# Zero fills of two row arrays in 33 transfers, one in front of a pair of chunks, instead of two whole ones

**Profile.** The page is one execution under the profiler, slowest core; times in us unless marked ns, Lnnn a source line. Parts: engine busy times, 40 slices in busy tenths (PEclk is TensorE's granted clock), DMA queues, the critical chain, the costliest instruction groups (busy, mean ns, idle before and its releaser), DMA issues.

```text
span 713.0 us, 12668 instructions
## 1 busy us (share of the span) xinstructions
PE 634.7 (89%) x3603; PEld 343.6 (48%) x3607; DVE 483.3 (68%) x1515; ACT 369.0 (52%) x1008; POOL 254.3 (36%) x267
## 2 busy tenths in 40 slices
PE   6999999996889988999999988999878899778976
PEld 2664444542444433444444433454554576556654
DVE  7865875654753777787688886677684656674685
ACT  3445445453436455556545656645556646663550
POOL 5246222221142124523125423223521253662582
PEclk8999999999999999999999999999988999999997
DMA  8101239999460104179990000507222256641132
GB/s 303 44 1 46 89 120 376 378 387 376 140 234 11 28 15 113 49 265 349 349 341 31 31 0 1 203 1 126 59 60 61 75 149 135 169 150 53 52 105 82
DMA packets 90731, 99.05 MB, mean 139 GB/s; under 512 B 29982, under 2 KB 81278, under 8 KB 90238
## 3 DMA queue, kind: packets, MB, share of 16 engines
q10 hardware_dynamic: 45344, 46.40, 19.3%
q1 hardware_dynamic: 39950, 37.21, 17.5%
q0 software_dynamic: 5376, 14.69, 6.7%
HBM read 27.96 MB, written 64.03 MB: 129 GB/s over the span
## 4 chain that ended last, share of the span: by engine, by line
PE 23%; DVE 22%; issue 18%; ACT 13%; DMA 10%; POOL 7%; POOLq 1%; DVEq 0%; SPq 0%; ACTq 0%
DMA stage<-weights 9%; DVE zbuf L1699 8%; PE Y L697 6%; ACT RING L1270 5%; PE U L1017 3%; PE Y L804 3%; PE G L697 3%; POOL W L1890 3%; POOL hl L1840 2%; PE U L697 2%; PE Y L1052 2%; ACT scr L1229 2%; ACT hh L1240 2%; DVE scr L1716 2%; DVE scr L1711 1%
## 5 line engine op out<-in xcount | busy, mean ns | idle before, releaser
L1840 POOL TENSOR_TENSOR hl<-scr,hh 128x512 f16<-128x512 f32 (+2 forms) x100 | 117.6, 1176 | 315.5 <-ACT hh L1240 314.0
L1699 DVE TENSOR_TENSOR_SCAN zbuf<-gam,RING 128x32 f32<-128x32 f32 x512 | 156.2, 305 | 91.3 <-ACT RING L1270 90.6
L1270 ACT ACTIVATE RING<-zbuf 128x16 f32<-128x16 f32 x512 | 111.1, 217 | 179.5 <-DVE zbuf L1699 174.1
L697 PE MATMUL G<-xT,W 128*128 128x512 f16 (+2 forms) x600 | 148.2, 384 | 16.5 <-ACT scr L1229 11.6
L697 PE MATMUL U<-xT,W 128*128 128x512 f16 (+2 forms) x600 | 148.5, 384 | 0.0
L697 PE MATMUL Y<-hh,W 128*128 128x512 f16 x352 | 119.4, 380 | 21.4 <-POOL hl L1840 21.1
L697 PEld LDWEIGHTS G<-xT,W 128*128 128x128 f16 (+3 forms) x600 | 59.7, 102 | 83.9 <-ACT scr L1229 12.4
L697 PEld LDWEIGHTS U<-xT,W 128*128 128x128 f16 (+3 forms) x600 | 62.1, 104 | 70.4 <-issue 3.6
L1711 DVE TENSOR_TENSOR scr<-scr,U 128x512 f32<-128x512 f32 (+2 forms) x100 | 67.4, 674 | 41.2 <-PE U L697 25.8
L1240 ACT ACTIVATE hh<-scr 128x512 f16<-128x512 f32 (+2 forms) x100 | 61.8, 618 | 36.6 <-DVE scr L1716 29.4
L1229 ACT ACTIVATE scr<-G 128x512 f32<-128x512 f32 (+2 forms) x100 | 58.6, 586 | 35.3 <-PE G L697 34.9
(11 more groups left out here) (197 smaller groups left out, 820.9 us busy)
## 6 DMA issues: line engine op xcount, KB each, us to landing
xrows<-zeros ACTq DMA_DIRECT2D x1, 22656.0 KB, 81.8
yrows<-zeros ACTq DMA_DIRECT2D x1, 22656.0 KB, 69.8
stage<-weights SPq DMA_DIRECT2D x20, 384.0 KB
yrows<-scr POOLq DMA_DIRECT2D x48, 128.0 KB
stage<-weights SPq DMA_DIRECT2D x14, 256.0 KB
parked<-RING SPq DMA_DIRECT2D x1, 3520.0 KB, 10.9
W<-parked SPq DMA_DIRECT2D x1, 3520.0 KB, 11.3
RING<-weights SPq DMA_DIRECT2D x8, 384.0 KB, 8.6
```

Of the source, the lines that this page charges most:

```text
L697: last = nc.tensor.matmul(bank_, w(wp), act(ap), start=start and n == 0, stop=stop and n == count - 1)
L1270: nc.scalar.activation(RING[:, (t + 1) % RING_T, ::2], zbuf[:, 1::2], ACT.Tanh).then_inc(state_done, 1)
L1699: nc.vector.tensor_tensor_scan(zbuf[:, :], gam[:, :], RING[:, t % RING_T, :], 0.0, ALU.mult, ALU.add)\
L1840: nc.gpsimd.tensor_tensor(hl[rows, a, :], h32[a][rows, :], hh[rows, a, :], ALU.subtract)\
```

**Timings so far.**

| | us |
|---|---|
| median of 3 runs | 712.93 (711.63 to 714.12) |
| the profiled execution | 714.77 |
| its span, first to last instruction | 713.0 |
| PE busy | 634.7 (89%) |
| DVE busy | 483.3 (68%) |
| ACT busy | 369.0 (52%) |
| POOL busy | 254.3 (36%) |
| mean granted TensorE clock | 0.97 |
| moved by DMA | 99.05 MB, of it 46.40 MB on the queue of the fills |

**Task.**

```python
xn = _layernorm(x, axis=-1)
x = x + _L0_attn_ref(xn, ...) + _L0_ffn_ref(xn, ...)
xn = _layernorm(x, axis=-1)
x = x + _L1_attn_ref(xn, ...) + _L1_ffn_ref(xn, ...)
```

**Modification.** The fill of `xrows` becomes 18 transfers of 9 or 10 times 128 rows: eleven in front of the pairs 0 to 10 of phase 0, seven in front of pairs 3 to 9 of phase 1. The fill of `yrows` becomes 15 transfers of 11 or 12 times 128 rows: eleven in front of the pairs of phase 2, four in front of pairs 0 to 3 of phase 3. They are still issued on ACT's queue. In a pair they come behind what was already in the list, except that in phase 0 they stand ahead of the query and the spread, and in phases 1 to 3 ahead of the query, the spread and the split of the states. The waits for the fills count all parts. The bytes written are the same. ACT's loops over pairs of phase 0 fall apart into single pairs, as each has something in front of it.

```diff
--- before.py
+++ after.py
@@ -70,6 +70,7 @@
 TILES = 24
 REGION = E1 * CAP + TILES * P
 ROWS = P + len(GROUPS) * REGION
+FILL_PARTS = (18, 15)
 HF = FE // 2
 SHARED_ROWS = (120, 120, 112)
 assert (len(GROUPS[0]) * COLS * K1 + E1 * (P - 1)) // P < TILES and sum(SHARED_ROWS) == SHARED * FE
@@ -356,7 +357,8 @@
                     woven[k].append(("route", (i + 1, 0)))
                     front[k + 2].append(("cw_turn", (i + 1, C)))
                 front[0].append(("sorter", ()))
-                front[5].append(("fill", (0,)))
+                for k in range(PAIRS):
+                    front[k].append(("fill", (0, k)))
             else:
                 front[O_TURN].append(("o_turn", (j, own)))
                 front[SUM_COPY].append(("sum_copy", (phase - 1, other)))
@@ -376,9 +378,14 @@
                 front[RANK].append(("rank", (phase - 1, C)))
                 woven[RANK].append(("place", (phase - 1, 0)))
                 front[SCATTER].append(("scatter", (phase - 1, 0)))
+                if phase == 1:
+                    for k in range(FILL_PARTS[0] - PAIRS):
+                        front[3 + k].append(("fill", (0, PAIRS + k)))
+                for part in range(FILL_PARTS[1]):
+                    if part // PAIRS == phase - 2:
+                        front[part % PAIRS].append(("fill", (1, part)))
                 if phase == 2:
                     woven[TABLE].append(("table", (0, 0)))
-                    front[3].append(("fill", (1,)))
                 if phase > 1:
                     for b in range(1, BATCH):
                         front[b - 1].append(("scatter", (phase - 2, b)))
@@ -1181,12 +1188,13 @@
                     act.wait_ge(h_done, (phase - 1) * CH0)
                 nc.scalar.activation(spread_slot(phase), C[:, :], ACT.Copy).then_inc(spread_copied, 1)
 
-            def fill(n):
+            def fill(n, part):
 
                 rows, empty = ((xrows, zeros.bitcast(f16)), (yrows, zeros.bitcast(f32)))[n]
+                first, end = (ROWS // P * (part + more) // FILL_PARTS[n] for more in (0, 1))
                 act.wait_ge(zeros_made, 1)
-                nc.scalar.dma_start(rows.rearrange("(n p) d -> p n d", p=P),
-                                    empty[:, :].unsqueeze(1).broadcast_to([P, ROWS // P, rows.shape[1]]))\
+                nc.scalar.dma_start(rows[first * P:end * P, :].rearrange("(n p) d -> p n d", p=P),
+                                    empty[:, :].unsqueeze(1).broadcast_to([P, end - first, rows.shape[1]]))\
                   .then_inc(filled[n], 16)
 
             share = {"fill": fill, "spread": spread, "norm_turn": norm_turn, "exp": exp, "cw_turn": cw_turn, "query": query,
@@ -1869,7 +1877,7 @@
 
             def scatter(j, b):
 
-                pool.wait_ge(filled[0], 16)
+                pool.wait_ge(filled[0], 16 * FILL_PARTS[0])
                 pool.wait_ge(row_done, j + 1)
                 pool.wait_ge(xr_tail, 2 * (j + 1))
                 for k in range(K1):
@@ -1902,7 +1910,7 @@
             def store_tiles(r):
                 pool.wait_ge(tile_y, r + 1)
                 if r == 0:
-                    pool.wait_ge(filled[1], 16)
+                    pool.wait_ge(filled[1], 16 * FILL_PARTS[1])
                 at = 2 * (r % HALF_TILES)
                 for t in range(2):
                     row = pool.value_load(tile_row[0:1, r // HALF_TILES, at + t:at + t + 1], min_val=P, max_val=ROWS - P)
```

**Outcome.** The kernel now needs 1.4% less time.

The changed kernel takes 703.5 us (median of 5 runs, 702.5 to 704.4), the kernel before 714.1 on the same chip (5 runs): a ratio of 0.9862, with a 95% interval of 0.9833 to 0.9891. The profiled execution took 703.5 us around a span of 701.8. The gain, 1.4%, is clear of the scatter of the runs.

A forecast was written before the change was run, and what follows sets the result against it. The bound was the weight loads behind the x fill in pairs 0 to 2 of phase 1. Terms -11.9 + 0 + 0.5 + 2.0 = -9.4 us took the median from 712.9 to 703.5 us; range 698 to 711.

The forecast's parts named there:

- (a): First four pairs of phase 1: moving the x fill away from the first three frees their weight loads, 11.9 us saved.
- The ceiling: The most that freeing the first four pairs of phase 1 from the x fill could give: 13.8 us.
- (b): Phase 0: eleven x parts instead of half the fill cost 0, at most 3.9 us over eleven pairs.
- The 1 us left for piece 28: Wait for this weight piece still expected, as the part before pair 10 of phase 0 meets its load: 1 us.
- (c): Pairs 3 to 9 of phase 1: seven x parts, one delaying the park, cost 0.5 us, between 0 and 3.4.
- the second rival: Phase 1: the park is late, with the part before pair 3 still in flight: 4.7 us instead of 0.5, 707.7; chance 0.10.
- (d): Phases 2 and 3: issuing 15 y parts on ACT costs 2.0 us, five times 0.4, between 0 and 6.6.
- DVE in the place of the loads: First four pairs of phase 1: DVE becomes the limit, they take 43.4 us, a gain of 5.8; 709.6 us; chance 0.17.
- The park late: Phase 1: parking delayed by fill parts, including the one before pair 3, costs 4.7 us instead of 0.5; 707.7; chance 0.10.
- Sparing less than it says: Pair 10 of phase 0: its part keeps piece 28 as late as before, 2.1 us lost, 705.6; chance 0.08.
- The issue on ACT: 18 pairs with recurrence steps: each issue takes 1.07 us uncovered, 19.3 in all, giving 720.3, slower; chance 0.06.
- Given back: Between 244 us and the end: the gain is lost to a wait where PE is not full, 712.9; chance 0.07.

The follow-up runs named there:

- e3: Changed kernel with both fills whole, xrows in front of pair 0 of phase 0, yrows of pair 3 of phase 2: 701.8 us, 703.8 when repeated.
- e12: Changed kernel with xrows in 17 parts, none in front of pair 10 of phase 0, and yrows whole: 701.8 us.
- e4: Changed kernel with the seven later x parts in front of pairs 0 to 6 of phase 1 instead of 3 to 9: 710.7 us.
- e1: Changed kernel with yrows whole again in front of pair 3 of phase 2, xrows still in 18 parts: 702.8 us.
- e2: Changed kernel with xrows whole in front of pair 5 of phase 0 as before, yrows still in 15 parts: 714.4 us.
- e0: The changed kernel measured again, unaltered, on the same chip as two candidates: 703.0 us.
- e11: Changed kernel with the seven x parts of phase 1 joined into one transfer in front of its pair 4: 703.2 us.
- e5: Changed kernel with 36 and 30 parts, two in front of each pair that had one, same bytes in the same places: 705.0 us.
- e7: Changed kernel with all seven x parts of phase 1 issued in a row in front of its pair 4: 727.5 us.
- e8: Changed kernel with xrows in 11 parts, all in phase 0, and yrows in 11 parts, all in phase 2: 708.7 us.
- e9: Changed kernel with both fills whole, xrows issued at about 29 us, before phase 0, yrows in front of pair 3 of phase 2: 702.5 us.

**Why the prediction was right, by its steps.**

**The bound** was right. The fill of xrows beside the double round trips of pairs 0 to 2 of phase 1 was the place, shown by taking it away (e3, e12), by putting parts back (e4) and by leaving the other array alone (e1, e2).

**(a), 11.9 us** measured 11.5 (49.2 to 37.7), 2.6 of it by the clock, which the step had not as a term of its own. The buffer's round trips, piece by piece in the changed kernel's timeline of ACT:

```profile
157.79 1.33 ACT L1118 ACTIVATE RING<-stage 128x416 f16<-128x416 f32 x4
...
162.62 0.77 ACT L1118 ACTIVATE RING<-stage 128x416 f16<-128x416 f32 x2 [0.54 <-DMA stage<-weights]
...
167.13 0.77 ACT L1118 ACTIVATE RING<-stage 128x416 f16<-128x416 f32 x2 [0.50 <-DMA stage<-weights]
...
171.82 0.72 ACT L1118 ACTIVATE RING<-stage 128x416 f16<-128x416 f32 x2 [0.35 <-DMA stage<-weights]
```

4.8, 4.5 and 4.7 us a trip, against the 4.7 of the step. The loads in the chain of waits, against the 5.76 and 6.10 of the earlier trace rows:

```profile
165.40 3.07 DMA stage<-weights
...
170.24 2.70 DMA stage<-weights
```

The loads are still what is late, by half a microsecond each, and DVE is next, as the step said: the last standstill of PE is behind it, though more by its tails of the pieces than by its normalisation. The ceiling was 13.8; the best run came to 12.3 (36.9).

**(b), 0 in phase 0**, measured 0.5. It is lost at one place. After a standstill of 2.17 us that the kernel before has too, PE here drops to the half clock until 76 us:

```profile
73.15 1.92 PE L781 MATMUL Y<-cst,scr 128*128 128x128 f32 x8
```

The turn took 1.04 us before. Whether the parts bring this is open. All fourteen profiles have the standstill (2.06 to 2.17 us); the half clock follows it in five of the nine with parts in phase 0 (this one, e0, e1, e4 and e11; not e5, e7, e8 and e12) and in none of the five without. ACT waits for the loads of phase 0 five times, 3.3 us in all, and PE loses nothing by that. The 1 us left for piece 28 was 2.18. What that costs the four pairs is at most some 0.8 us (e12), and two profiles of one kernel differ by 0.4 to 0.5.

**(c), 0.5 for the park**, measured 0, because PE's lead took all of it; the park itself was late much as the step said. It took 12.7 us, 1.8 more than before, and was issued 0.9 us later in relation to pair 4, so it landed 11.5 us after the start of that pair and not 8.8: 2.7 us, where the step had 3.4 by bytes. ACT idled 4.23 us until it landed and it could copy the inputs; before, it had idled 3.57 us there, for PE's product. PE did not feel the 0.7 us.

```profile
189.75 0.36 SPq L655 DMA_DIRECT2D parked<-RING  x1
...
202.55 1.14 ACT L1173 ACTIVATE RING<-Y,ubias 128x512 f32<-128x512 f32 x1 [4.23 <-DMA parked<-RING]
```

The 0.9 us go with the part in front of pair 3: SP's seven small transfers ahead of the park took 3.65 us beside it, and 2.78 in the kernel before. That is the part which the second rival named, and its argument against (issued before SP comes to the park) overlooked these seven. The other 1.8 us go with how soon the next part comes. In the five profiles where it is issued 2.3 us behind the park, the park takes 12.7 or 12.8 us; where fill is issued 3.2 us (e7, e11) or 4.0 us (e4) behind it, the park takes 10.5, 11.1 and 10.8. By the Trainium skill's rule (DMA: Bandwidth & Descriptors, Queues, rings and completion order) the park is hardly delayed. e7 and e11, nine megabytes behind the park, agree with it, where a sharing by bytes would have given 25 to 34 us; the 1.8 us of the changed kernel it does not give. There the fill does wait for the park as well: the part in front of pair 4, issued at 192.03, took 13.9 us to land where most take about 6. No run isolates what lengthens the park.

**(d), 2.0 for the y parts**, measured 0.65. The step took ACT's issue for time of its engine wherever ACT had other work in front. In phase 2 all eleven cost nothing at any mark, also in pairs 1 and 4, because the issue overlaps the activation before it; only pairs 2 and 3 of phase 3 pay.

The sum of the spans: -11.5 + 0.5 + 0 + 0.65 = -10.4, against -11.2 measured. The 0.8 us left lie after the phases, where the shift moves by up to 2 us back and forth in most runs; which run it is decides more there than the change, and I did not follow it further. Against the median on the same chip the gain was 10.6 us where 9.4 was forecast, with (d) the term most off. That the forecast of 703.5 is the measured median to the tenth is luck: the gain was 1.2 us larger, and the kernel before measured 1.2 us more beside it (714.1) than the 712.9 that the forecast started from.

**The rivals.** DVE in the place of the loads: no, except for the 1.81 us. The park late: it was, by 2.7 us, and it cost PE nothing. Sparing less than it says: true in its mechanism, at most 0.8 us in the changed kernel, 5.7 us with a part of 1.7 times the size (e8). The issue on ACT: wrong for parts spread over pairs, and real where they stand together, 24 us for seven (e7). Given back: no, the shift holds for 200 us.

**What to carry to other kernels.**

A large transfer without a deadline should be placed by the latency that other loads need, not by how busy the DMA engines are: here 82 us of full traffic cost 1.5 us beside loads that are five pieces ahead (e3), while 30 us of the same traffic, in the kernel before, cost 11.5 us beside loads that go round two buffers twice a pair. Work out the round trip of the buffer with and without the traffic, and compare it with the compute time per round. Once the place is right, the number of parts is secondary: one transfer in front of pair 0 did as well as 33, and parts issued back to back stall the issuing engine.

**What the runs showed of the hardware that I had not expected.**

- An issue on ACT's queue (0.38 us) ran beside the activation before it and cost nothing where that took 0.6 us; behind a 0.22 us activation it showed by 0.3 us.
- One transfer of 22656 KB or of 8832 KB was issued in 0.38 to 0.44 us, but of seven transfers of 1280 or 1152 KB in a row, each from the second on held ACT for 3.4 to 5.2 us; two of 640 KB in a row took 0.38 and 0.54 us at 183 us of e5, and a second issue took up to 2.7 us elsewhere.
- Beside a parking of 3520 KB in rows of 27.5 KB, a part of the fill in rows of 1 KB waited (13.9 us to land in place of 6) and the parking hardly did (10.5 to 12.8 us in place of 10.9), while loads in rows of 2 KB took twice as long beside the same fill (5.7 to 6.1 us, and 2.7 and 3.1 without).
- PE's standstill of 2.1 to 2.2 us in phase 0 was followed by the half clock in five profiles and not in nine; one of 2.01 us (e9) was followed by it and one of 1.81 us (the changed kernel) not. Of the loss over the four pairs it made 2.6 of 11.5 us before, 2.0 of 7.0 in e4 and 1.9 of 5.7 in e8.
